# Stage 1 of a graph layer: pair products on one engine, small statistics on two others, attention columns in another product

**Profiler page.** The page is one execution under the profiler, slowest core; times in us unless marked ns, Lnnn a source line. Parts: engine busy times, 40 slices in busy tenths (PEclk is TensorE's granted clock), DMA queues, the critical chain, the costliest instruction groups (busy, mean ns, idle before and its releaser), DMA issues. The chain is left out here.

```text
span 1362.7 us, 29375 instructions
## 1 busy us (share of the span) xinstructions
PE 1200.8 (88%) x9695; PEld 908.9 (67%) x9695; DVE 1033.3 (76%) x2112; ACT 699.9 (51%) x1560; POOL 807.4 (59%) x663
## 2 busy tenths in 40 slices
PE   3998989898997699988998989984599999999993
PEld 2655555555554477766776767763599899999993
DVE  3888888888887589788888888765467676777764
ACT  2333333333332577656665665651466666666662
POOL 4888888888898577667666776754003231313133
PEclk9999999999898799999998999996699999999997
DMA  2111111111112211111111111231313142323200
GB/s 80 57 54 52 52 53 54 55 52 51 50 47 18 57 36 33 45 43 41 39 44 40 40 40 41 60 99 45 108 49 86 56 110 65 104 65 111 73 14 15
DMA packets 69439, 76.16 MB, mean 56 GB/s; under 512 B 29497, under 2 KB 58394, under 8 KB 69251
## 3 DMA queue, kind: packets, MB, share of 16 engines
q1 hardware_dynamic: 41990, 55.61, 14.1%
q0 software_dynamic: 26688, 18.77, 5.9%
q10 hardware_dynamic: 696, 0.95, 0.2%
HBM read 41.94 MB, written 35.90 MB: 57 GB/s over the span
## 5 line engine op out<-in xcount | busy, mean ns | idle before, releaser
L1274 POOL DMA_INDIRECT out<-res,token x64 | 98.6, 1541 | 305.9 <-DVE res L1447 291.3
L801 ACT ACTIVATE sq<-p_sel 128x500 f32<-128x500 f32 (+1 forms) x425 | 226.9, 576 | 95.3 <-PE p_sel L880 92.8
L246 DVE TENSOR_TENSOR feat<-kv 125x2048 f32<-125x2048 f32 x100 | 216.9, 2169 | 38.0 <-POOL kv L320 37.5
L880 PE MATMUL p_sel<-q_hlT,sel 128*128 128x250 f32 x800 | 179.0, 327 | 10.3 <-ACT sq L801 10.3
L246 POOL TENSOR_TENSOR feat<-kv 125x1024 f32<-125x1024 f32 x50 | 165.0, 3300 | 4.2
L1392 DVE TENSOR_TENSOR h_lo<-h,h_hi 128x492 fp32r<-128x492 f32 x128 | 84.9, 667 | 98.3 <-ACT h_hi L1300 97.2
L880 PEld LDWEIGHTS p_sel<-q_hlT,sel 128*128 128x128 f32 x800 | 125.1, 195 | 51.5 <-ACT sq L801 30.8
L1371 PE MATMUL p_o<-w_hi,h_hi 128*123 128x256 f32 x512 | 146.2, 286 | 1.2 <-DVE h_lo L1392 1.0
L1371 PE MATMUL p_o<-w_hi,h_lo 128*123 128x256 f32 x512 | 143.8, 281 | 0.0
L1371 PE MATMUL p_o<-w_lo,h_hi 128*123 128x256 f32 x512 | 143.7, 281 | 0.0
L1296 ACT ACTIVATE h<-p_h,b_now 128x492 f32<-128x492 f32 x128 | 85.1, 665 | 75.0 <-PE p_h L1348 68.4
(11 more groups left out here) (207 smaller groups left out, 3070.8 us busy)
## 6 DMA issues: line engine op xcount, KB each, us to landing
q_all<-in_w SPq DMA_DIRECT2D x16, 1024.0 KB, 9.3
slots<-blank SPq DMA_DIRECT2D x24, 334.4 KB
slot_rows<-slots SPq DMA_DIRECT2D x16, 501.6 KB
table<-t_st SPq DMA_DIRECT2D x50, 127.0 KB
x_all<-in_x SPq DMA_DIRECT2D x50, 125.0 KB
out<-row SPq DMA_DIRECT2D x25, 250.0 KB
out<-res,token POOLq DMA_INDIRECT x64, 5.2
q_all<-in_b SPq DMA_DIRECT2D x1, 984.0 KB
```

The lines of the kernel that those rows point to most:

```text
L246: return eng.tensor_tensor(feat[:, u, R * g + r0:R * g + r1, 0:NF].rearrange("p h (d i) -> p h d i", d=ND), view(k, 0, [[KVW, r1 - r0], [0 ...
L801: act.activation(o, p_sel[k % 3][:, 0:n], ACT.Square).then_inc(s_sqd, 1)
L880: mm = pe.matmul(bank[:, c * NP:(c + 1) * NP], sel[:, (head % 2) * CH + ch, :], q_hlT[:, p, head // 2, :], start=True, stop=True)
L1274: pool.indirect_dma_start(out, bass.IndirectOffsetOnAxis(ap=token[:, (2 * p + b - 2) % 4, i:i + 1], axis=0), res[:, b, i, :], None, bounds ...
```

**Starting point.**

| what | before |
|---|---|
| median of 3 runs | 1366.94 us (1365.89 to 1368.33) |
| span of the profiled execution | 1362.7 us |
| busy: TensorE, VectorE, ScalarE, GpSimd | 1200.8, 1033.3, 699.9, 807.4 us |
| tile steps of stage 1 | from about 30 to 437 us of the span, 50 tiles, 8.2 us each |
| 240 to 360 us: busy TensorE, VectorE, ScalarE, GpSimd | 109.9, 103.8, 39.0, 104.7 of 120 us |
| 240 to 360 us: granted TensorE clock | 0.96 |

**Computes.**

```python
xn = _layernorm(x, axis=-1)
xt = jnp.matmul(xn, weight).reshape(-1, heads, out_ch)       # graph part
alpha_l = jnp.einsum('ehd,hd->eh', xt[row], attn_l)
alpha_r = jnp.einsum('ehd,hd->eh', xt[col], attn_r)
...
q, k, v = (qkv[0], qkv[1], qkv[2])                            # xn @ Wqkv.T + bqkv
qn = _normalize(q * scale) * (scale * temperature)
kn = _normalize(k) * scale
kv_mod = jnp.einsum('bhni,bhnj,bhne->bhije', kn, kn, vN)      # products of pairs of k
kv = jnp.einsum('bhnd,bhne->bhde', kn, vN)
```

**Modification.** All pair products move to VectorE, in two instructions of 4 heads each; GpSimd's quarter goes. GpSimd takes over the floor (two instructions), the factor, and 1/std (an addition, a power, and a shift). ScalarE takes the normalised row and squares straight from PSUM; its root for std goes. The 8 attention columns are no longer six products of their own; the graph columns and they form one product of 264 columns, and v one of 256, in separate PSUM banks. The bias product has 128 rows, of which 126 are zero, and comes first.

```diff
-        b_two = sb("b_two", [2, 3 * D], F32R)
-        ones2 = sb("ones2", [2, PT], F32R)
-        floor2 = sb("floor2", [PT, 2 * H])
+        b_two = sb("b_two", [128, 3 * D], F32R)
+        ones_r = sb("ones_r", [128, PT], F32R)
         gain = sb("gain", [PT, 2 * H])
         eps_t = sb("eps_t", [PT, 1])
+        half_t = sb("half_t", [PT, 1])
...
-        p_t = [ps("p_t0"), ps("p_t1")]
+        p_t = ps("p_t")
         p_qk = [ps("p_qk0"), ps("p_qk1")]
-        p_vx = ps("p_vx")
+        p_v, p_x = ps("p_v"), ps("p_x")
         p_acc = [ps("p_acc0"), ps("p_acc1")]
         p_sum = ps("p_sum")
+        p_turn = [p_t, p_x]
...
-        W_READY = 6
-
-        PH = 2
-
-        def pairs(eng, u, g, r0, r1):
-
-            k = kv[:, u, R * g + r0:R * g + r0 + 1, 1 + HD:2 + HD]
+        W_READY, INITS = 6, 8
+
+        def pairs(eng, u, g):
+
+            k = kv[:, u, R * g:R * g + 1, 1 + HD:2 + HD]
             return eng.tensor_tensor(
-                feat[:, u, R * g + r0:R * g + r1, 0:NF].rearrange("p h (d i) -> p h d i", d=ND),
-                view(k, 0, [[KVW, r1 - r0], [0, ND], [1, HD]]), view(k, 0, [[KVW, r1 - r0], [1, ND], [1, HD]]), ALU.mult)
+                feat[:, u, R * g:R * g + R, 0:NF].rearrange("p h (d i) -> p h d i", d=ND),
+                view(k, 0, [[KVW, R], [0, ND], [1, HD]]), view(k, 0, [[KVW, R], [1, ND], [1, HD]]), ALU.mult)
...
-                pool.memset(floor2[:, 0:H], (EPS / SCALE) ** 2).then_inc(s_init, 1)
-                pool.memset(floor2[:, H:2 * H], EPS ** 2).then_inc(s_init, 1)
+                pool.memset(half_t[:], -0.5).then_inc(s_init, 1)
+                pool.memset(b_two[:].bitcast(F32), 0.0).then_inc(s_init, 1)
...
                 def step(t, u, div):
-                    pool.wait_ge(s_fac, t + 1)
-                    pool.wait_ge(s_qk, t + 1)
-                    wait(pool, s_kv, t - 1)
-                    wait(pool, s_kk, 2 * (t - 1))
-                    k = kv[:, u, :, 1 + HD:1 + 2 * HD]
-                    pool.tensor_tensor(k, qk[:, u, D:2 * D].rearrange("p (h d) -> p h d", h=H),
-                                       fac[:, u, H:2 * H].unsqueeze(2).to_broadcast([PT, H, HD]),
-                                       ALU.mult).then_inc(s_kn, 1)
-                    pool.wait_ge(s_kn, t + 1)
-                    pool.sem_inc(s_met[1], 1)
-                    pool.tensor_scalar(kv[:, u, :, 1 + 2 * HD:KVW], kv[:, u, :, 1 + HD:1 + HD + ND], 1.0, None,
-                                       ALU.mult).then_inc(s_wrap, 1)
-                    pool.wait_ge(s_wrap, t + 1)
-                    pairs(pool, u, 1, PH, R).then_inc(s_kkp, 1)
-                    pool.tensor_tensor(feat[:, u, :, NF:NF + ND], kv[:, u, :, 1 + HD:1 + HD + ND],
-                                       kv[:, u, :, 1 + HD + ND:1 + 2 * HD], ALU.mult).then_inc(s_d16, 1)
-                    pool.tensor_tensor(q_all[:, t, :].rearrange("p (h d) -> p h d", h=H),
-                                       qk[:, u, 0:D].rearrange("p (h d) -> p h d", h=H),
-                                       fac[:, u, 0:H].unsqueeze(2).to_broadcast([PT, H, HD]),
-                                       ALU.mult).then_inc(s_qn, 1)
-                run(pool, 0, TILES, step)
+                    if inside(t + 3, TILES):
+                        pool.wait_ge(s_mv, t + 4)
+                        wait(pool, s_rstd, t + 2)
+                        pool.tensor_tensor(var_e[:, 1 - u:2 - u], mv[:, 1 - u, 1:2], eps_t[:], ALU.add).then_inc(s_ve, 1)
+                        pool.wait_ge(s_ve, t + 4)
+                        wait(pool, s_xn, t + 2)
+                        pool.tensor_tensor(rstd[:, 1 - u:2 - u], var_e[:, 1 - u:2 - u], half_t[:], ALU.pow
+                                           ).then_inc(s_rstd, 1)
+                        pool.wait_ge(s_rstd, t + 4)
+                        pool.sem_inc(s_met[1], 1)
+                        pool.tensor_scalar(shift[:, 1 - u:2 - u], mv[:, 1 - u, 0:1], rstd[:, 1 - u:2 - u], -1.0,
+                                           ALU.mult, ALU.mult).then_inc(s_shift, 1)
+                    if inside(t, TILES):
+                        pool.wait_ge(s_ss, t + 1)
+                        wait(pool, s_norm, t - 1)
+                        pool.sem_inc(s_met[1], 1)
+                        for at, least in ((0, (EPS / SCALE) ** 2), (H, EPS ** 2)):
+                            pool.tensor_scalar(ssm[:, u, at:at + H], ss[:, u, at:at + H], least, None, ALU.max
+                                               ).then_inc(s_ssm, 1)
+                        pool.wait_ge(s_rn, t + 1)
+                        wait(pool, s_qn, t - 1)
+                        wait(pool, s_kn, t - 1)
+                        pool.tensor_tensor(fac[:, u, :], rnorm[:, u, :], gain[:], ALU.mult).then_inc(s_fac, 1)
+                        pool.wait_ge(s_fac, t + 1)
+                        pool.wait_ge(s_qk, t + 1)
+                        wait(pool, s_kv, t - 1)
+                        wait(pool, s_kk, 2 * (t - 1))
+                        k = kv[:, u, :, 1 + HD:1 + 2 * HD]
+                        pool.tensor_tensor(k, qk[:, u, D:2 * D].rearrange("p (h d) -> p h d", h=H),
+                                           fac[:, u, H:2 * H].unsqueeze(2).to_broadcast([PT, H, HD]),
+                                           ALU.mult).then_inc(s_kn, 1)
+                        pool.wait_ge(s_kn, t + 1)
+                        pool.sem_inc(s_met[1], 1)
+                        pool.tensor_scalar(kv[:, u, :, 1 + 2 * HD:KVW], kv[:, u, :, 1 + HD:1 + HD + ND], 1.0, None,
+                                           ALU.mult).then_inc(s_wrap, 1)
+                        pool.tensor_tensor(feat[:, u, :, NF:NF + ND], kv[:, u, :, 1 + HD:1 + HD + ND],
+                                           kv[:, u, :, 1 + HD + ND:1 + 2 * HD], ALU.mult).then_inc(s_d16, 1)
+                        pool.tensor_tensor(q_all[:, t, :].rearrange("p (h d) -> p h d", h=H),
+                                           qk[:, u, 0:D].rearrange("p (h d) -> p h d", h=H),
+                                           fac[:, u, 0:H].unsqueeze(2).to_broadcast([PT, H, HD]),
+                                           ALU.mult).then_inc(s_qn, 1)
+                run(pool, -3, TILES, step)
...
+                act.wait_ge(s_init, INITS)
 
                 def step(t, u, div):
+                    if inside(t + 2, TILES):
+                        act.wait_ge(s_shift, t + 3)
+                        wait(act, s_tp, t + 1)
+                        act.activation(xn[:, u, :], x_all[:, t + 2, :], ACT.Identity, bias=shift[:, u:u + 1],
+                                       scale=rstd[:, u:u + 1]).then_inc(s_xn, 1)
                     if inside(t + 1, TILES):
                         act.wait_ge(s_tp, t + 2)
                         wait(act, s_vxmm, t)
                         wait(act, s_lo, t)
                         act.activation(xT_hi[:, 1 - u, :, :].rearrange("p k n -> p (k n)"),
-                                       p_t[1 - u][:, 0:2 * PT], ACT.Copy).then_inc(s_hi, 1)
+                                       p_t[:, 0:2 * PT], ACT.Copy).then_inc(s_hi, 1)
                     if inside(t, TILES):
-                        act.wait_ge(s_alrmm, t + 1)
-                        act.activation(alr[:, t, :], p_t[u][0:PT, 2 * PT:2 * PT + 2 * GH], ACT.Copy).then_inc(s_alr, 1)
-                        wait(act, s_tst[u], div(0, 2) * 16)
-                        act.activation(t_st[:, u, D:TW], p_t[u][0:PT, 2 * PT:2 * PT + GH], ACT.Copy).then_inc(s_ar, 1)
                         act.wait_ge(s_qkmm, t + 1)
+                        wait(act, s_ss, t - 1)
+                        act.activation(qk_sq[:, u, :], p_qk[u][0:PT, :], ACT.Square).then_inc(s_sq, 1)
                         wait(act, s_qn, t - 1)
                         act.activation(qk[:, u, :], p_qk[u][0:PT, :], ACT.Copy).then_inc(s_qk, 1)
-                        act.wait_ge(s_qk, t + 1)
-                        wait(act, s_ss, t - 1)
-                        act.activation(qk_sq[:, u, :], qk[:, u, :], ACT.Square).then_inc(s_sq, 1)
-                        act.wait_ge(s_ssm, t + 1)
+                        act.wait_ge(s_ssm, 2 * (t + 1))
                         wait(act, s_rn, t - 1)
                         act.activation(norm[:, u, :], ssm[:, u, :], ACT.Sqrt).then_inc(s_norm, 1)
                         act.wait_ge(s_vxmm, t + 1)
                         wait(act, s_kv, t - 1)
                         act.activation(kv[:, u, :, 1:1 + HD],
-                                       p_vx[0:PT, 0:D].rearrange("p (h d) -> p h d", h=H), ACT.Copy).then_inc(s_v, 1)
-                        act.activation(t_st[:, u, 0:D], p_vx[0:PT, D:2 * D], ACT.Copy).then_inc(s_xt, 1)
-                    if inside(t + 3, TILES):
-                        act.wait_ge(s_mv, t + 4)
-                        wait(act, s_rstd, t + 2)
-                        act.activation(std[:, 1 - u:2 - u], mv[:, 1 - u, 1:2], ACT.Sqrt,
```

(157 more changed lines are left out.)

2 lines of the change are left out of this document (removed).

**Predicted.** VectorE and GpSimd together were taken to close the stage 1 loop. Chain terms of 2.6, 0.5, 2.2, 1.9 and 2.7 minus some 0.6 gave 9.3 us a tile, some 51 us more over 50 tiles: 1418 us, between 1368 and 1460.

**Effect.** New time over old: 1.0317, so slower.

| | before | after |
|---|---|---|
| median | 1367.24 us (1365.89 to 1368.33, 4 runs) | 1409.76 us (1406.79 to 1409.98, 4 runs) |
| ratio to before | | 1.0317, interval 1.0298 to 1.0336 |
| span of the profiled execution | 1362.7 us | 1407.9 us |
| busy TensorE, VectorE, GpSimd, 240 to 360 us | 109.9, 103.8, 104.7 us | 93.6, 82.6, 102.5 us |
| granted TensorE clock, 240 to 360 us | 0.96 | 0.87 |

What follows compares the result with a forecast made beforehand.

Steps and rivals of the forecast that it cites:

- the two engines exclude each other: Stage 1 tile loop: two-input SBUF instructions of VectorE and GpSimd do not overlap; VectorE's pairs last 4.24 us instead of 2.29.
- pair products on one engine save time: Stage 1 tile: all pair products on VectorE take 2 x 2.25 us, about 1.0 us a tile less.
- The chain of a step: Stage 1 tile: the new steps chain VectorE and GpSimd, about 9.3 us a tile after some 0.6 off for overlaps.
- The way to the other side: Small GpSimd instructions slip in beside VectorE's pairs: about 7.8 us a tile, near 1347 us; chance of faster 0.18.
- TensorE: Stage 1 tile: TensorE loses six small products, gets shorter and is not the bound.
- a lower clock could add time: TensorE idles more after the change, so its clock could fall and add to the time; no size given.

**Why the prediction was right.**

The kernel was forecast at 1418 us, between 1368 and 1460, slower with a chance of 0.78. It takes 1409.76 us, 42.5 us more than before where 51 were forecast.

**The main cause.** The small statistics that went to GpSimd stand in the chain that closes the tile loop, and most of their cost is the order in which they stand there. The norm of q and k needs only the floor (the lower bound on their sums of squares), and GpSimd makes variance, power and shift of a later row first. With those three put behind the floor, and not a single instruction less, the kernel takes 1358.35 us instead of 1409.76. The whole move of the statistics, with the new order of VectorE's step that came with it, costs 65.5 us: with TensorE's old products and all pair products on VectorE, the kernel takes 1417.06 us with that move and 1351.55 without. How much of it is the new order on VectorE, no run shows. In the trace of the changed kernel VectorE waits 2.45 us of every 9.11 us step for the norm, and of that 1.39 us are the variance, power and shift. In the last tiles, where they are absent, the step is 7.76 us.

**That the two engines exclude each other: right, and the statement was too narrow.** The prediction said that two-input instructions on SBUF of VectorE and GpSimd do not overlap. After the change, a factor of 16 elements a row lasts 2.13 us beside pairs of 2.23 (0.22 in the one tile without them), and the scaling of q 2.68 us beside pairs of 2.55. But on GpSimd's side one input is enough: in the kernel with the floor first, the floor's two instructions, 8 elements a row from one tensor, last 2.50 us beside the first pairs and 0.44 without them. On VectorE's side, the sum of squares (one input) ran beside GpSimd's scaling of k and lasted 0.68 us, and with the floor first, the low part (one of its two inputs in PSUM) ran beside the copy of k's first elements (0.55 us) and lasted 0.42; elsewhere they last 0.67 to 0.69 and 0.39 to 0.42. The Trainium skill, "SBUF — State Buffer", section "Who interferes with whom", says that a VectorE instruction with two SBUF inputs contends with a GpSimd instruction that reads SBUF, and one with at most one SBUF input outside the two-port modes doesn't; by that rule, the trace agrees for the factor, the scaling of q, the floor, the sum of squares and the low part.

**That pair products on one engine save time: right in its way, too large in its size.** The prediction had about 1.0 us less a tile, as GpSimd's quarter was to cost its full 2.1 us in every tile. With all pairs on VectorE and nothing else changed the kernel takes 1351.55 us, 14 less than before (ratio 0.9897), and the step falls from 8.14 to 7.79 us. Before the change, in every other tile VectorE had its pairs done in 2.29 us and worked on beside GpSimd's, so the quarter cost less there. The error did not reach the forecast, which was added up from the new chain and not from this saving. So the part of the change that its size suggests as the main one gains 14 us, and the rest loses more than four times that.

**The chain of a step: the right path, and a sum that is close in part by luck.** The prediction had 9.3 us and the trace has 9.12. From the end of the first pairs to the root behind the floor it had 2.6 and the trace 2.3 (314.80 to 317.10); for root and the part of 1/norm ahead of the pairs 0.5 and 0.42; for the second pairs 2.2 and 2.23; from their end to the next first pairs 1.9 and 1.62; for those 2.7 and 2.55. The terms add up to 9.9, 0.8 too much; the prediction took off some 0.6 for overlaps that it read from no row, and the trace shows none on this chain. The two errors nearly cancel. The loss of a tile was forecast at 1.02 us (51 over 50 tiles) and is 0.88 by the loop (9.11 against 8.23), which makes 7 of the 8.5 us between 51 and 42.5.

**The way to the other side: did not happen.** It was that GpSimd's small instructions slip in beside the pairs, the factor first of all. The factor was held up in 49 of the 50 tiles, in all that had pairs beside it.

**TensorE: right.** With its old products put back in the changed kernel the step is 9.10 us instead of 9.11; in the tiles at a granted clock of 1.00 it waits 1.86 us for the pairs with the old products and 3.11 with the new, so they save it about 1.25 us, which nobody uses. The warning that a lower clock could add time was groundless here: the granted clock from 240 to 360 us was 0.87 after the change and 0.93 with the old part, at the same step, and in the changed kernel the step is 9.11 us also where the granted clock is 0.50 for 6 us. The new products save about 5 us at the start of the loop, where the first tiles wait for TensorE (the second 1/norm starts at 44.14 us instead of 49.00).

**What stays open.** The 1358.35 us with the floor first are still 7 us above the 1351.55 us of the pairs alone. The trace shows VectorE waiting 1.15 us (1.5 in every other tile) ahead of the low part, by way of the held-up shift and ScalarE; no run took that wait away. Nor did a run put VectorE's first pairs back ahead of the sums of squares, so the part of the new VectorE order in the 65.5 us stays open.

**What to carry to other kernels.**

When small instructions go to another engine, place them by the loop that they join, not by how busy that engine is: what the next wait needs comes first, and what only a later tile needs stands in the gap where the other engine works on the answer. A small instruction that is held up behind a long one of the other engine lasts until that one ends, so 16 elements cost 2.1 us here and 0.22 alone. Whether it is held up depends on the inputs of both, so look for such lengths in the trace before moving it. Less busy time on the engines says nothing as long as one chain runs through them.

**What the runs showed of the hardware that was not expected.**

A GpSimd power of one element that runs when the pairs start did not hold them up: in the kernel with the floor first it runs from 306.60 to 307.16 us, the pairs start at 306.81, and they take 2.23 us, what they take elsewhere. It is the same in all 46 tiles of that kernel in which the pairs start while the power runs. The Trainium skill, "SBUF — State Buffer", section "SBUF: two separate sides", says that of a VectorE instruction with two SBUF inputs and a GpSimd one that reads SBUF, the one that starts first gets the shared pair of ports for the whole instruction. By that rule the pairs would have been held up for the 0.35 us that the power still ran, and this trace doesn't bear it out for a single element; why, no run shows. The product of 128 elements does delay the pairs, by nearly what is left of it when they start: in the changed kernel they take 2.55 us, against 2.23 without it, where 0.41 us of the product are left, and 2.46 us where 0.30 are left.
